# Convolutional attention beside a top-2 expert layer: front laid out anew, head mixing per batch, and the output projection in three fp32r passes

**Trace summary.** How to read it: one execution, slowest core, us unless ns; L and a number is a source line. 1 busy time by engine, 2 the same in 40 slices (tenths; PEclk the granted TensorE clock), 3 DMA queues, 4 the chain that set the end, 5 groups by cost and what they waited for, 6 DMA issues and landing times. The chain is left out here.

```text
span 971.5 us, 17302 instructions
## 1 busy us (share of the span) xinstructions
PE 908.1 (93%) x5448; PEld 798.6 (82%) x5449; DVE 380.2 (39%) x753; ACT 317.0 (33%) x905; POOL 406.1 (42%) x258
## 2 busy tenths in 40 slices
PE   4899985999999999999999999999987999999986
PEld 3688865999999999999999999999966877777765
DVE  7556205222222222222322222222226766666662
ACT  2221005111211211211121121121115987778774
POOL 1002732906706607639049092400001666556564
PEclk9999996999999999999999999999999999999999
DMA  7002982523513513525225252511100142422222
GB/s 293 1 1 100 413 323 93 171 108 103 170 43 113 166 37 119 164 66 162 88 67 173 75 167 94 192 65 35 32 22 23 34 131 77 138 70 85 69 69 95
DMA packets 37349, 108.01 MB, mean 111 GB/s; under 512 B 4544, under 2 KB 5568, under 8 KB 37312
## 3 DMA queue, kind: packets, MB, share of 16 engines
q1 hardware_dynamic: 19760, 65.57, 19.6%
q0 software_dynamic: 6320, 21.50, 6.8%
q10 hardware_dynamic: 11232, 20.45, 6.5%
HBM read 77.62 MB, written 29.88 MB: 111 GB/s over the span
## 5 line engine op out<-in xcount | busy, mean ns | idle before, releaser
L64 PE MATMUL bank<-whi,xTh 128*128 x624 | 218.5, 350 | 4.4 <-DVE xTl L934 4.4
L66 PE MATMUL bank<-whi,xTl 128*128 x624 | 215.6, 346 | 0.0
L65 PE MATMUL bank<-wlo,xTh 128*128 x624 | 214.4, 344 | 0.0
L875 ACT ACTIVATE silu<-bank 128x384 f32<-128x384 f32 x78 | 39.4, 505 | 442.1 <-PE bank L66 442.1
L687 POOL CAST whi<-shared 128x1536 fp32r<-128x1536 f32 (+2 forms) x49 | 67.5, 1377 | 229.2 <-PE bank L818 196.6
L694 POOL TENSOR_TENSOR wlo<-shared,whi 128x1536 fp32r<-128x1536 f32 (+1 forms) x42 | 150.9, 3592 | 3.4
L64 PEld LDWEIGHTS bank<-whi,xTh 128*128 128x128 f32 x624 | 118.4, 190 | 6.8 <-issue 5.0
L65 PEld LDWEIGHTS bank<-wlo,xTh 128*128 128x128 f32 x624 | 118.3, 190 | 2.6
L66 PEld LDWEIGHTS bank<-whi,xTl 128*128 128x128 f32 x624 | 117.9, 189 | 0.4
L929 DVE TENSOR_TENSOR act<-silu,bank 128x384 f32<-128x384 f32 x78 | 42.9, 550 | 163.1 <-PE bank L805 163.1
L1236 ACT ACTIVATE s<-s,nmax 128x128 f32<-128x128 f32 x256 | 99.2, 391 | 12.0 <-DVE nmax L1315 11.8
(11 more groups left out here) (188 smaller groups left out, 1444.8 us busy)
## 6 DMA issues: line engine op xcount, KB each, us to landing
shared<-in_experts SPq DMA_DIRECT2D x28, 768.0 KB, 4.4
shared<-in_experts SPq DMA_DIRECT2D x14, 832.0 KB, 4.5
xrow<-dispatched_rows ACTq DMA_DIRECT2D x39, 256.0 KB, 2.6
expert_rows<-ysb ACTq DMA_DIRECT2D x39, 256.0 KB, 2.0
qkv_parts<-staged SPq DMA_DIRECT2D x9, 512.0 KB, 5.7
qkv<-qkv_parts POOLq DMA_DIRECT2D x3, 1536.0 KB, 7.7
res<-in_x SPq DMA_DIRECT2D x16, 256.0 KB
out<-res SPq DMA_DIRECT2D x16, 256.0 KB, 2.0
```

Of the source, the lines that this page charges most:

```text
L64: nc.tensor.matmul(out, hi, rhi, start=first, stop=False)
L65: nc.tensor.matmul(out, hi, rlo, start=False, stop=False)
L66: return nc.tensor.matmul(out, lo, rhi, start=False, stop=last)
L875: s.activation(silu[:, f0:f0 + f], (hA1, hB1)[part][:, 0:f], ACT.Silu).then_inc((siluA, siluB)[part], 1)
```

**Starting point.**

| what | value |
|---|---|
| time, median of 3 (lowest, highest) | 973.74 us (973.11, 974.23) |
| profiled execution, its span | 973.49 us, 971.5 us |
| PE busy | 908.1 us (93%) |
| DVE, ACT, POOL busy | 380.2, 317.0, 406.1 us |
| PE busy of 0:190 us (front and start of the experts) | 157.0 us |
| PE busy of 190:700 us (experts) | 510.0 us |
| PE busy of 730:972 us (back) | 215.8 us |
| loads of expert rows into xrow, median to landing | 2.6 us |

**Reference program.**

```python
# x: (4, 512, 512) f32; W = 128, 16 heads of 64, blocks of 128 tokens; 8 experts, 2 of them per token, F = 800
xn = layernorm(x)
# attention branch
qkv = conv1d(xn, conv_w, 'SAME') + conv_b            # 3 taps, 512 -> 3*128
q, k, v = split(qkv, 3)                              # blocks of 128 tokens
qh, kh, vh = (einsum('btd,dhe->bthe', a, w) + b for a, w, b in ((q, wq, bq), (k, wk, bk), (v, wv, bv)))
p = softmax(where(causal, einsum('bqhe,bkhe->bhqk', qh / 8, kh), -1e9))
o = einsum('bqhe,hed->bqd', einsum('bhqk,bkhe->bqhe', p, vh), wo) + bo
attn = o @ proj_w + proj_b                           # 128 -> 512
# expert branch
probs = softmax(xn @ gate_w.T); top 2, renormalised
ffn = sum over the 2 experts of gate * ((silu(xn @ w1.T) * (xn @ w3.T)) @ w2.T)
out = x + attn + ffn
```

**Change tried.** In SBUF, `xT1` no longer lies where expert 0's first pieces land, each third of the convolution weights has a tensor of its own, and `staged` shrinks to two units. The loads of expert 0's pieces are issued once the third convolution weight is split, ahead of the stores of q, k and v. The splits, transposes, router matmuls and normalisations take other places among the convolution parts. In the back, `mix` handles the 512 tokens of a batch with each weight load (two halves of 256 tokens for the last batch), in the bank of the values; its result is split into two fp32r parts, and `widen` runs three fp32r passes instead of one fp32 matmul. The additions of expert rows come four steps later, and two per step at the end.

```diff
-        t["att"] = lo_quarter("att", [P, 2, P])
+        t["att"] = lo_quarter("att", [P, 2, LEN], F32R)
+        t["pj"] = lo_quarter("pj", [P, 2, DM], F32R)
         t["qkv"] = (t["qkv0"], t["qkv1"])
...
-        base, end = t["base"], 229344
-        early = Placed(nc, base, base + 4 * PIECE_AT[FIRST])
-        cwf = early("cwf", [P, PROJ, NJ, W])
-        xT1 = early("xT1", [P, 2, DC, LP], F32R)
-        middle, rest = Placed(nc, base + 4 * PIECE_AT[FIRST], t["quarter"][2]), Placed(nc, t["quarter"][2], end)
-        xT0, xT2 = middle("xT0", [P, 2, DC, LP], F32R), middle("xT2", [P, 2, DC, LP], F32R)
+        UNIT = 4 * 2 * NJ * W
+        base, end, quarter = t["base"], 229344, t["quarter"]
+
+        cwf = nc.alloc_sbuf_tensor_at("cwf", [P, PROJ, NJ, W], F32, offset=base)
+        middle = Placed(nc, base + 4 * PIECE_AT[FIRST], quarter[2])
+        xT2, xT0 = middle("xT2", [P, 2, DC, LP], F32R), middle("xT0", [P, 2, DC, LP], F32R)
+        staged = middle("staged", [P, 2, 2, LEN], F32R)
+        rest = Placed(nc, quarter[2], quarter[3] - UNIT)
+        xT1 = rest("xT1", [P, 2, DC, LP], F32R)
         xT = (xT0, xT1, xT2, xT0)
-
-        staged = rest("staged", [P, 2, PROJ, 2, LEN], F32R)
-        cw = rest("cw", [P, 2, PROJ, NJ, W], F32R)
-        xb = rest("xb", [P, NT, DM])
-        zrow = middle("zrow", [P, DM])
-        gTf, g128 = middle("gTf", [P, DC, NE]), middle("g128", [P, DC, P], F32R)
-        lT = nc.alloc_sbuf_tensor_at("lT", [2 * NE, 2, LEN], F32, offset=t["shared_at"])
+        late = Placed(nc, quarter[3] - UNIT, end)
+        cw2, cw0, cw1 = (late(f"cw{n}", [P, 2, NJ, W], F32R) for n in (2, 0, 1))
+        cw = (cw0, cw1, cw2)
+        xb = late("xb", [P, NT, DM])
+        first_part = Placed(nc, t["shared_at"], base)
+        lT = first_part("lT", [2 * NE, 2, LEN])
+        zrow = first_part("zrow", [P, DM])
+        gTf, g128 = first_part("gTf", [P, DC, NE]), first_part("g128", [P, DC, P], F32R)
         stats, mv = rest("stats", [P, NT, 6]), rest("mv", [P, NT, 2])
         var, std, rstd, tmp = (rest(n, [P, NT]) for n in ("var", "std", "rstd", "tmp"))
-        less, ones = middle("less", [P, P]), middle("ones", [P, P])
+        less, ones = first_part("less", [P, P]), first_part("ones", [P, P])
...
-            for u in range(PROJ, 2 * PROJ):
-                store_qkv(u)
+                sp.dma_start(qkv_d[u // PROJ, u % PROJ], staged[:, u % 2].bitcast(F32)).then_inc(t["qkv_stored"][u % 2], 16)
+
             sp.wait_ge(cw_lo, PROJ)
             for i in range(FIRST):
                 at = slice(PIECE_AT[i], PIECE_AT[i + 1])
                 sp.dma_start(t["first_raw"][:, at], experts[0, :, at]).then_inc(t["first_loaded"], 16)
+            for u in range(PROJ, 4):
+                store_qkv(u)
             sp.wait_ge(routed, 1)
             for e in range(NE):
                 r = sp.value_load(padrowi[0:1, e:e + 1], min_val=0, max_val=DUMP - P)
                 sp.dma_start(xg_d[bass.ds(r, P), :], zrow[:]).then_inc(zero_sent, 16)
-            for u in range(2 * PROJ, UNITS):
+            for u in range(4, UNITS):
...
                 if p == 3:
-                    router(0)
-                if p == 4:
                     transpose_x(4)
                     transpose_x(5)
-                if p == 5:
+                if p == 4:
+                    router(0)
                     transpose_x(6)
                     transpose_x(7)
+                if p == 6:
                     transpose_logits(0)
                 if p == 7:
-                    router(1)
                     transpose_x(8)
                     transpose_x(9)
                 if p == 8:
+                    router(1)
                     transpose_x(10)
                     transpose_x(11)
+                if p == 10:
                     transpose_logits(1)
-                if p == 10:
-                    router(2)
                     transpose_x(12)
                     transpose_x(13)
                 if p == 11:
+                    router(2)
                     transpose_x(14)
                     transpose_x(15)
-                    transpose_logits(2)
                 if p == 12:
                     router(3)
+                    transpose_logits(2)
                 if p == 13:
                     transpose_logits(3)
-                if p == 17:
+                if p == 16:
                     ranks()
...
             def hi_conv(u):
                 b, n = u // PROJ, u % PROJ
                 a.wait_ge(conv_done, u + 1)
-                if b == 3:
-                    a.wait_ge(t["qkv_stored"][1], 16 * PROJ)
-                s.activation(converted(b)[:, n, 0, :], banks[CONV_BANKS[u % 3]][:], ACT.Identity, bias=t["cb"][:, n:n + 1])\
+                if u >= PROJ + 2:
+                    a.wait_ge(t["qkv_stored"][u % 2], 16 * ((u - PROJ) // 2))
+                s.activation(converted(u)[:, 0, :], banks[CONV_BANKS[u % 3]][:], ACT.Identity, bias=t["cb"][:, n:n + 1])\
                     .then_inc(conv_hi, 1)
             deviations(0)
             deviations(1)
-            for i in range(TPB):
-                hi_x(i)
+            hi_x(0)
+            hi_x(1)
             hi_cw(0)
+            hi_x(2)
+            hi_x(3)
             a.wait_ge(gate_loaded, 16)
             a.wait_ge(zeroed, 1)
             s.activation(g128[:, :, 0:NE], gTf[:], ACT.Copy).then_inc(g_hi, 1)
@@ -439,24 +445,26 @@
             hi_cw(1)
             a.wait_ge(columns_loaded, 16)
             hi_conv(0)
-            copy_lT(0)
             hi_x(4)
             hi_x(5)
-            deviations(3)
+            hi_cw(2)
             hi_x(6)
             hi_x(7)
-            hi_cw(2)
+            copy_lT(0)
+            deviations(3)
             hi_conv(1)
-            copy_lT(1)
             hi_x(8)
             hi_x(9)
-            deviations(4)
+            copy_lT(1)
             hi_x(10)
             hi_x(11)
+            deviations(4)
             hi_conv(2)
+            hi_x(12)
+            hi_x(13)
             copy_lT(2)
-            for i in range(12, 16):
-                hi_x(i)
+            hi_x(14)
+            hi_x(15)
             hi_conv(3)
...
             norm(0)
             norm(1)
-            for i in range(TPB):
-                lo_x(i)
+            lo_x(0)
+            lo_x(1)
             lo_cw(0)
+            lo_x(2)
+            lo_x(3)
             d.wait_ge(g_hi, 1)
             v.tensor_tensor(g128[:, :, NE:2 * NE], gTf[:], g128[:, :, 0:NE].bitcast(F32), ALU.subtract).then_inc(g_lo, 1)
             norm(2)
             lo_cw(1)
-            lo_conv(0)
             lo_x(4)
             lo_x(5)
-            norm(3)
+            lo_conv(0)
+            lo_cw(2)
             lo_x(6)
             lo_x(7)
-            lo_cw(2)
+            norm(3)
             lo_conv(1)
             lo_x(8)
             lo_x(9)
-            norm(4)
             lo_x(10)
             lo_x(11)
+            norm(4)
             lo_conv(2)
...
-            for b in range(1, BATCH):
-                pool.wait_ge(t["qkv_stored"][b], 16 * PROJ)
...
+                if i == 4:
+                    a.wait_ge(t["qkv_stored"][0], 16 * 4)
+                    a.wait_ge(t["qkv_stored"][1], 16 * 5)
...
-        def wo_step(n):
-            return 8 * (n // TPB) + 5 + 2 * (n % TPB) if n < 3 * TPB else STEPS - 3 + n % TPB
-
-        def at_step(g):
-            wo = [n for n in range(NT) if wo_step(n) == g]
-            outs = [n for n in range(NT) if wo_step(n) + 1 == g]
-            return (wo or [None])[0], (outs or [None])[0]
+
+        LAST = BATCH - 1
+        HALF = LEN // 2
+
+        def mixed_at(g):
+            return (g - 9) // 8 if g >= 9 and (g - 9) % 8 == 0 and (g - 9) // 8 < LAST else None
+
+        def widened_at(g):
+            b, k = (g - 10) // 8, (g - 10) % 8
+            return b * TPB + k if g >= 10 and k < TPB and b < LAST else None
+
+
+        def added_at(g):
+            units = range(max(g - 4, 0), g - 3) if g < 28 else range(2 * g - 32, 2 * g - 30)
+            return [(u // TOPK, u % TOPK) for u in units]
         def out_bank(n):
-            return OUT_BANK if n < 3 * TPB else FILL_BANKS[n % 2]
+            return PV_BANK if n < LAST * TPB else (FILL_BANKS[0], S_BANKS[0], PV_BANK, PT_BANKS[0])[n % TPB]
+
+        def mix_bank(part):
+            return PV_BANK if part < LAST else FILL_BANKS[part - LAST + 1]
+
+        def mix_columns(part):
+            return slice(0, LEN) if part < LAST else slice((part - LAST) * HALF, (part - LAST + 1) * HALF)
...
-                n, k = st // 2, st % 2
                 if st + 2 < STEPS:
                     scale(st + 2)
-                if n + 1 < NT:
-                    gather(n + 1, k)
-                add(n, k)
+                for n, k in added_at(st):
+                    if n + 1 < NT:
+                        gather(n + 1, k)
+                    add(n, k)
...
-                if fill_bank(p) == OUT_BANK and p >= AHEAD:
```

(179 more changed lines are left out.)

**Effect.** Faster: a run takes 2.8% less time than it did.

| | before | after |
|---|---|---|
| median of the runs | 973.99 us | 946.78 us (946.36 to 947.89) |
| ratio | | 0.972 (0.9704 to 0.9737) |
| profiled execution, its span | 973.49 us, 971.5 us | 946.36 us, 944.6 us |
| PE busy | 908.1 us (93%) | 900.1 us (95%) |

The account below looks back on a forecast made before the run. The prediction took TensorE, busy 93% of the span, to bound every stage. From 973.7 us it subtracted 10 us for the front and 15 us for the back, giving 949 us, range 940 to 961.

Parts of the forecast that it names:

- Front: 7 us from the waits of the convolution: Convolution at the kernel's start: reordered weight splits shorten two TensorE waits and the slow clock after one, 7 us saved.
- the first wait: First convolution part: TensorE's 3.90 us wait for the split weights shrinks by 1.5 us through earlier splitting.
- The wait of 3.87 us: Third unit of the convolution: TensorE's wait for split weights, claimed to vanish entirely.
- this term of 1.5 us: Convolution, behind the third unit's wait: about 1.5 us of slow clock claimed to go with that wait.
- Front: 3 us because the pieces no longer meet the scatter: First expert rows: with expert 0's pieces loaded far ahead of the scatter, TensorE's release after 6.4 us improves by 3 us.
- The expert stage stays: Expert stage, between front and back: claimed to keep its time, no gain or loss.
- Back: 6 us from three fp32r passes: Output projection in the back: 48 fp32r passes at 0.23 us take 11 us instead of 17.7, 6 us less.
- Back: 4 us from 512 columns per weight load: Mixing in the back: 512 columns per weight load cut busy time from 32.3 to 28.5 us, 4 us less.
- Back: 7 us from waits, 4 us lost to new ones: Back: 7 us of waits before mixing and projection go; values sharing their bank wait anew, costing 4 us.
- the feared case of 979 us: Back: values wait for VectorE's late addition, 2 us in 12 steps and three mixes, 30 us; slower had chance 0.04.
- Back: 2 us from the start: Start of the back: its reordered work saves about 2 us.

**Why the prediction was right.**

**The main cause.** The kernel went from 973.99 to 946.78 us mainly because TensorE stands less beside its work. Its busy time fell by 8 us of the 26.9 us that the span lost; the busy time of the projections even rose, from 17.7 to 22.4 us. The largest part is 15.7 us in the 25 steps of the back between the second and the twenty-seventh: eight steps of a batch went from 57.66 to 51.42 us while a plain step, one without mixing or output projection, kept its 5.22 us. With the output projection put back into bank 2 behind the values, and VectorE's addition in its old order (950.84 us), 2.20 us of the 6.24 us per batch came back; with the fp32 matmul alone put back (948.58 us) 0.65 us; with the mixing weights loaded four times as often (947.21 us) 0.27 us. So of the 6.24 us at most 0.92 us are cheaper or fewer instructions, 2.20 us are the bank and place of the projection, and 2.6 us are put down to mixing once per batch instead of four times (by difference; 1.78 us of them stood as waits in the trace before). About 0.5 us per batch is left unassigned.

**Direction and sum.** The forecast was 949 us, 940 to 961; the gain of 25 us against 27 measured has the right size, and the direction had its reason in the waits. But several terms missed and cancelled, so that the sum came so near is in part luck: front and experts gave 7.1 us where 10 were forecast, the back 19.8 us where 15 were.

**Front: 7 us from the waits of the convolution.** Measured 5.34 us up to its end. The step that failed is the first wait: the first part starts 1.24 us earlier (16.85 instead of 18.09 us; 1.5 expected), but the passes there run at a pitch of 0.43 us until about 21.2 us before and 21.7 us after, and at 0.23 us only from then on. So the earlier passes were slow ones, and at the thirteenth pass 0.38 us of the 1.24 were left. PE's timeline before, then after:

```profile
22.44 0.40 PE L64 MATMUL bank<-xT,cw 128*128 128x512 f32 x1
...
22.06 0.39 PE L64 MATMUL bank<-xT,cw 128*128 128x512 f32 x1
```

The wait of 3.87 us went as said, and with it a slow stretch behind it, with a granted clock of 0.66 in 44:48 us, as its passes in the kernel before show:

```profile
45.37 0.63 PE L64 MATMUL bank<-xT,cw 128*128 128x512 f32 x1
...
48.36 0.54 PE L65 MATMUL bank<-xT,cw 128*128 128x512 f32 x1
```

These seven pitches took 2.99 us where 0.23 us each would be 1.6, so this term of 1.5 us was right (an estimate from the pitches: 1.4 us). A new wait of 0.72 us came for a normalisation now placed later. About 0.4 us of the stretch is left unassigned.

**Front: 3 us because the pieces no longer meet the scatter.** The size was near and the reason wrong. The forecast was that the loads of expert 0's first weight pieces no longer delay the first expert rows. The first expert transpose moved 2.12 us closer to the end of the convolution (8.48 instead of 10.60 us). With the pieces loaded late again (948.15 us) it stayed at 8.34 us. What differs in the trace is the instruction on ScalarE that issues their load, 4.01 us before, 0.40 us after and 0.40 us in that run too; that it is the cause was not tested, and why it was long was not found. The early load has another use: without it the convolution waits 1.39 us for its two staging slots.

**The expert stage stays.** It did, nearly: from the first expert transpose to the back it takes 0.36 us longer (573.96 us before, 574.32 us after). Two things cancel in that. From the first transpose to the second tile's first pass it takes 16.12 us instead of 17.59, as the slow clock behind the wait for the first rows ends earlier in it (0.50 until about 151 us, against about 161 us before). After the second tile's start at 160.47 us the granted clock fell to 0.67 in 162:167 us, where it was 1.00 in the matching stretch before (170:175 us): the next eight groups of three passes and the transposes behind them took 6.52 us instead of 4.95. The whole of front and experts gave 7.1 us, not 10.

**Back: 6 us from three fp32r passes.** This term was mis-sized. It set 48 passes at 0.23 us, 11 us, against 17.7 us of busy time (a difference of 6.7, entered as 6), a pitch against durations that contain a modelled tail. The fp32 matmul adds 0.85 us to a step and the three passes 0.70 us: 0.16 us per call, 2.6 us for 16 calls if all lay on the path, and in three of the steps nothing, as TensorE waits for additions there.

**Back: 4 us from 512 columns per weight load.** Mis-sized in the same way: the busy time fell as said, from 32.3 to 28.7 us, but four times the weight loads alone cost 0.27 us per batch. The Trainium skill, page "TensorE: Matmul & The Clock Gate", section "Step-by-step: what each phase is for", says that the next weights are loaded while the running matmul streams; by that rule, fewer loads buy little. The trace agrees, with 0.27 us for 24 more matmuls and their weight loads.

**Back: 7 us from waits, 4 us lost to new ones.** Here lay the gain. Over three batches the projection's bank and place are 6.6 us and the separate mixings 7.8 us, if every batch is like the one measured, together more than the 7 us put down. The waits shown ahead of mixing and projection before were 5.8 and 5.3 us, but a stop seems to cost more than the idle time its row shows. A step with a projection was 1.54 us longer than a plain one; the matmul is 0.85 and the shown wait 0.44 of it, 0.25 us is neither. The same section of the Trainium skill says that the drain of one matmul overlaps the fill of the next in a stream, and the section "Single matmul latency" puts the constant of a lone bf16 matmul at 166 ns at the full clock. An estimate by that page is 0.17 us per stop, of the order of the 0.25 us here; no run isolates it for these fp32 matmuls. New waits did come, at the third batch only: 0.91, 0.93, 1.37 and 1.38 us before the values of four steps. But the same four steps had waits before the change too, of 0.31, 1.27, 1.01 and 1.27 us for the copies of the transposed softmax, and the last five steps took 28.49 us before and 28.30 after, though one of them took 8.42 us at a clock of 0.71 and 0.86, where it took 7.65 us at 1.00 in the run with the pieces late. So the 4 us set against the gain were not lost. One of these steps before, then after:

```profile
936.41 1.09 PE L1157 MATMUL bank<-pT,vh 128*64 128x128 f32 x16 [1.27 <-ACT pT L1243]
...
918.09 1.09 PE L1183 MATMUL bank<-pT,vh 128*64 128x128 f32 x16 [1.38 <-DVE res L1369]
```

In the first two batches no such wait stands before the values: the work placed between projection and values hid the addition. This also answers the feared case of 979 us, in which the values wait 2 us for the addition in each of 12 steps: it asked which instruction stands ahead of the addition, not how much TensorE has to do meanwhile.

**Back: 2 us from the start.** It gave 6.1 us up to the second step. The order is 3.0 us of it: with the old order alone put back (950.27 us), the stretch took 29.40 us against 26.42. The other 3.1 us fit the slow clock in the kernel before, 0.63, 0.73 and 0.85 in three stretches of 4 us (3.2 us by an estimate from them), that did not come back with the order.

**The end.** It was not priced. From the last values to the end it takes 14.32 us instead of 12.13; in three other runs with the same end it took 14.33 to 16.49 us. Two additions of expert rows per step are made at the end, the chain of waits runs over GpSimd, and the granted clock is 0.66 in 934:938 us. The lines of it, from the gather on:

```profile
926.31 0.99 POOL ye L1090
927.30 0.02 issue
927.32 1.29 POOL res L1101
928.61 0.02 issue
928.63 0.02 POOLq L1099
928.65 0.11 issue
928.76 3.42 DMA ye<-expert_rows,y_slot
932.17 0.02 issue
932.20 0.72 ACT ye L1283
932.92 0.37 ACT att L1288
```

With the high part of the last batch's first split moved ahead of ScalarE's weighing of the gathered rows, TensorE's wait for this split fell from 2.56 to 0.15 us, and TensorE waited 3.76 us for the next split, which stands behind the following rows: 946.08 us against 946.78, no gain outside the spread of the runs. Neither moving both splits nor undoing the later additions was tried.

**What to carry to other kernels.**

Price a change by what it adds to a step: take the distance between the starts of two equal marks, with and without the work in question. A row's duration or a group's busy time contains overlap: read so, cheaper matmuls were worth 10 us here, and measured by steps under 3 us in the first three batches (0.92 us each). Where small pieces of work each make the bounding engine stop for another engine, gather them and put independent work between the piece and its consumer: four stops made into one were worth 2.6 us per batch by difference, the saved weight loads 0.27 us. And when work is deferred to free the middle, price the end, where nothing is left to hide it.

**What the runs showed of the hardware.**

The granted clock fell behind a wait in one kernel and not behind the same wait in another: with waits of 1.93 and 2.18 us it was 0.63 and 0.73 in the stretches between and around them, and 1.00 throughout with waits of 1.92 and 2.20 us at the same places. It fits 3.1 us of a difference that the order of the work seemed to explain. The same stands at the second expert tile: a wait of 1.88 us was followed by 1.00, and one of 1.84 us in the changed kernel by 0.67 in 5 us.

A DMA issue on ScalarE took 4.01 us in the kernel before and 0.40 us at the same place in the changed kernel and all six runs made from it; the weight split behind it in program order started 4.06 us after the start of the issue in the kernel before (at 149.43 us) and 0.44 us after it in the changed kernel (at 140.14 us). That it is not the traffic of the pieces shows in the run that loaded them late: 0.40 us there too.

More weight loads cost this fp32 mixing little: 64 records of 128 columns took 7.31 us and 16 records of 512 columns 7.03 us.

Work that starts earlier in a slow stretch gains less than it moves. The fp32r passes of the convolution ran 0.43 us apart until 21.2 us in one kernel and 21.7 us in the other, 0.23 us apart behind that, and a start 1.24 us earlier was worth 0.38 us at the thirteenth pass. The profile shows a granted clock of 1.00 there in both, so this slow stretch is seen in the pitch alone.
